# Turning the last half batch's row maxima ahead of the second value product

### Which function is being tuned?

```python
q = (x @ W_q).reshape(b, n, HEADS, DIM_HEAD)
k = (context @ W_k).reshape(b, j, HEADS, DIM_HEAD)
v = (context @ W_v).reshape(b, j, HEADS, DIM_HEAD)
sim = jnp.einsum('bihd,bjhd->bhij', q, k) * scale
sim = jnp.where(mask[:, None, None, :], sim, max_neg)
attn = jax.nn.softmax(sim, axis=-1)
out = jnp.einsum('bhij,bjhd->bihd', attn, v).reshape(b, n, INNER)
return out @ W_o + b_o
...
x = x + jnp.tanh(g_xattn[0]) * _L0_xattn_ref(_layernorm(x, axis=-1), ctx_768, mask_BxS2_bk0, ...)
x = x + jnp.tanh(g_ffn[0]) * _L0_ffn_ref(_layernorm(x, axis=-1), L0_ffn_W1, L0_ffn_b1, ...)
```

### Which lines change?

In step 12, the first of the last batch, the two uses of `bank_misc` change places: the turn of the last half batch's maxima stands directly behind pair 12's scores, and the second product for the values follows it. Before, the values stood behind the scores and the turn at the end of the step, behind pair 11's attend. Since ScalarE takes its list from the same function, it now copies both between pair 12's two exponentials, the maxima first. The other batches are as they were.

```diff
             if k == 0:
-                uses += [("scores", ("values", b, 1)), ("maxima", ("max", b, 1))] if here else []
+                rows_first = [("scores", ("max", b, 1)), ("scores", ("values", b, 1))]
+                values_first = [("scores", ("values", b, 1)), ("maxima", ("max", b, 1))]
+                uses += (rows_first if b == last else values_first) if here else []
```

### What does the profiler show before the change?

The page is one execution under the profiler, slowest core; times in us unless marked ns, Lnnn a source line. Parts: engine busy times, 40 slices in busy tenths (PEclk is TensorE's granted clock), DMA queues, the critical chain, the costliest instruction groups (busy, mean ns, idle before and its releaser), DMA issues.

```text
span 151.9 us, 3521 instructions
## 1 busy us (share of the span) xinstructions
PE 136.2 (90%) x1203; PEld 112.5 (74%) x1203; DVE 89.9 (59%) x236; ACT 75.1 (49%) x185; POOL 65.4 (43%) x86
## 2 busy tenths in 40 slices
PE   5979868989999999999999899796959999999940
PEld 5958657758767877779666577485949999999940
DVE  0596985786658975789784675966711343433210
ACT  1545626667676466673647536201016555665700
POOL 7763003667863313333165333726400444554460
PEclk9999999999999999999999999999599999999995
DMA  4950000693945929669569450111143452000000
GB/s 125 234 151 0 5 1 0 221 289 120 325 103 195 306 74 310 165 165 286 144 195 289 99 184 0 37 39 69 69 121 115 136 137 85 9 25 29 19 0 0
DMA packets 20852, 18.52 MB, mean 122 GB/s; under 512 B 2915, under 2 KB 19088, under 8 KB 20836
## 3 DMA queue, kind: packets, MB, share of 16 engines
q1 hardware_dynamic: 18340, 15.94, 37.1%
q0 software_dynamic: 864, 1.58, 3.2%
q10 hardware_dynamic: 1632, 0.79, 2.1%
HBM read 8.10 MB, written 10.59 MB: 123 GB/s over the span
## 4 chain that ended last, share of the span: by engine, by line
PE 73%; DVE 9%; DMA 9%; issue 3%; ACT 2%; POOL 2%; SPq 0%; ACTq 0%; POOLq 0%
PE bank_pv L1080 9%; PE banks_s L1062 7%; PE banks_s L1232 5%; PE banks_s L1055 4%; PE bank_pv L1232 4%; PE bank_q L1248 4%; PE bank_misc L1248 4%; PE bank_misc L1093 4%; PE bank_pv L1084 4%; DMA wq_sb<-in_L_xattn_W_q_dram 3%; PE banks_s L1020 3%; PE banks_s L1024 3%; DVE maxima L708 2%; PE bank_misc L976 2%; PE bank_q L976 2%
## 5 line engine op out<-in xcount | busy, mean ns | idle before, releaser
L438 POOL TENSOR_TENSOR p_sum<-probs 128x512 f32<-128x512 f32 x16 | 20.7, 1291 | 41.8 <-ACT probs L563 35.9
L563 ACT ACTIVATE probs<-banks_s,mask_bias 128x512 f32<-128x512 f32 x32 | 21.3, 685 | 10.2 <-PE banks_s L1062 10.2
L708 DVE TENSOR_REDUCE maxima<-banks_s 128x4 f32<-128x1024 f32 x16 | 19.6, 1223 | 10.7 <-PE banks_s L1024 10.5
L1080 PE MATMUL bank_pv<-probs,v_sb 128*64 128x256 f32 x128 | 17.3, 392 | 0.0
L494 POOL DMA_INDIRECT out_dram<-a_place,probs x7 | 7.5, 1067 | 16.7 <-DVE a_place L936 16.7
L932 DVE COPY w_tile<-w_sb 128x516 f32 x15 | 6.4, 430 | 13.3 <-issue 7.9
L612 ACT ACTIVATE xsT<-banks_s 128x128 f32<-128x128 f32 x15 | 4.1, 277 | 20.0 <-PE banks_s L1222 20.0
L1080 PEld LDWEIGHTS bank_pv<-probs,v_sb 128*64 128x64 f32 x128 | 7.7, 136 | 4.5 <-ACT probs L563 0.4
L533 ACT ACTIVATE qk_hi<-bank_q 128x512 fp32r<-128x512 f32 x13 | 7.8, 598 | 5.3 <-PE bank_q L978 5.2
L702 DVE TENSOR_TENSOR qk_lo<-bank_q,qk_hi 128x512 fp32r<-128x512 f32 x13 | 8.9, 687 | 2.4 <-ACT qk_hi L533 2.1
L1055 PE MATMUL banks_s<-neg_rows,first_rows 64*128 64x512 f32 x32 | 8.0, 493 | 2.4 <-DVE maxima L708 1.4
(11 more groups left out here) (223 smaller groups left out, 339.4 us busy)
## 6 DMA issues: line engine op xcount, KB each, us to landing
routed<-pad SPq DMA_DIRECT2D x13, 642.5 KB, 6.8
w_sb<-in_L_ffn_W_dram SPq DMA_DIRECT2D x4, 768.0 KB, 6.9
rows<-routed SPq DMA_DIRECT2D x8, 128.5 KB, 2.1
w_sb<-in_L_ffn_W_dram SPq DMA_DIRECT2D x2, 512.0 KB, 5.5
probs<-routed SPq DMA_DIRECT2D x6, 128.5 KB, 2.2
x_sb<-in_x_dram SPq DMA_DIRECT2D x2, 256.0 KB, 4.7
ctx_sb<-in_ctx_dram ACTq DMA_DIRECT2D x2, 192.0 KB, 5.0
wq_sb<-in_L_xattn_W_q_dram ACTq DMA_DIRECT2D x1, 256.0 KB, 4.8
```

Source lines behind the costliest of these rows:

```text
L438: pool.tensor_tensor(p_sum[:, n % 2, :], probs[:, n % 2, 0, :], probs[:, n % 2, 1, :], ALU.add)\
L563: act.activation(probs[:, n % 2, jb, :].rearrange("p (k n) -> p k n", k=2), banks_s2[:, :, jb * S:(jb + 1) * S], ACT.Exp, bias=mask_bias[: ...
L708: dve.tensor_reduce(maxima[:, b, 2 * hp:2 * hp + 2, :].rearrange("p h n -> p (h n)"), banks_max(m)[:, :, :].rearrange("p k (n j) -> p (k n ...
L1080: pe.matmul(dst[DH * k:DH * (k + 1), 0:S], v_sb[:, b % 2, jb, h * DH:(h + 1) * DH], probs[:, n % 2, jb, k * S:(k + 1) * S], start=(jb == 0 ...
```

### What were the times without the change?

| what | us |
|---|---|
| median of three runs | 154.34 |
| lowest and highest | 154.05, 155.11 |
| the profiled execution's own time | 153.7 |
| its span | 151.9 |
| TensorE matmul busy | 136.2 (90%) |
| VectorE busy | 89.9 (59%) |
| ScalarE busy | 75.1 (49%) |
| GpSimd busy | 65.4 (43%) |
| TensorE's share of the chain that ended last | 73% |

### Did it help?

The kernel needs nearly the same time, 0.49% more.

The changed kernel takes 155.11 us in the median of 20 runs, the kernel before 154.33 us in 20 runs on the same chip. The ratio is 1.0049 with an interval of 1.0027 to 1.0071, which is 0.76 us slower. All ratios here leave out the slow executions, those over 1.5% above the fastest of the same kernel, and so differ a little from the quotients of the medians. The profiled execution took 155.18 us with a span of 153.4 us, against 153.7 and 151.9 before.

The account below looks back on a forecast made before the run. The prediction took TensorE to be dense around the change, idle only 0.58 us ahead of pair 14's scores, with no slack behind them. Its sum was 154.34 + 1.1 - 0.58 = 154.9 us, range 154.2 to 155.6.

Parts of the forecast that it names:

- The new stall: Pair 12's values wait for ScalarE to empty the shared bank, starting 1.27 us later; pair 13's scores shift 1.1 us.
- The old wait: TensorE's 0.58 us idle ahead of pair 14's scores goes away, as the rows start 1.7 us earlier, landing near 84.5.
- The way to a better time that the prediction named: ScalarE takes the maxima without the stall reaching pair 13's scores; only the 0.58 us is left, giving 153.8 us.

### Why the time was predicted right, and one of its two terms was wrong

The prediction was 154.9 us for a kernel that took 155.11, 0.56 us slower where 0.76 was measured (ratio 1.0049, 1.0027 to 1.0071). It reached that by two terms, and only one of them held. That the number came out so near is in part luck: up to pair 14's scores the trace lost 1.55 us and not the forecast 0.5.

**The new stall: right.** It said that the values must now wait until ScalarE has emptied the bank, behind the first exponential, and that pair 13's scores start about 1.1 us later. The wait in the trace is 0.81 us. Measured from pair 12's scores, TensorE is ready for pair 14's after 8.14 us in place of 7.25, so the term is 0.89 us, a little less than forecast. Two runs price it alone: with three experts' weights held back in both orders, the new order was 0.9 us slower than the old one (154.81 against 153.88 us), with no wait for the rows in either.

**The old wait: wrong.** It said that the row transfer starts 1.7 us earlier, lands near 84.5 us, and that the 0.58 us wait ahead of pair 14's scores goes away. It did start 1.97 us earlier, but landed at 87.69 us in place of 86.23, and the wait grew to 1.24 us (0.87 in a second trace). The step that failed was to take the 3.01 us of the transfer in the trace before as its own time and carry it to an earlier start. From the start of its second issue it took 6.44 us there, and it takes 1.8 us where neither stores nor weights are open beside it.

**The main cause of the outcome** is this late landing. The rows that pair 14's scores need land at 87.69 us in place of 86.23, although they were issued 1.97 us earlier. Pair 14's scores start when the rows land, whatever the values did before, so in the changed kernel the stall of 0.81 us lies hidden in the wait. A kernel with the new order but a bank of its own for the turned maxima has no stall, and it took 157.25 us, 1.2% more than before. It waited 1.69 us for the rows, and the granted clock then fell to 1.2 GHz, at which 16 projections took 3.31 us in place of 2.05.

**Why the rows are late.** The rows' transfers finish only just behind GpSimd's two indirect stores of token rows, issued at 78 and 80 us on another queue: 0.3 to 0.4 us behind them in the trace of before and in that of the changed kernel. Those stores land late while the experts' weights are moved. They took 6.3 us to land before and 7.7 us after, because the change also brought the last two experts' weights, issued behind the rows, from 83.90 to 81.93 us, on top of the three experts' weights and the stores still under way. Three edits of the changed kernel, each of them alone, took the wait away and left the same 8.1 us between pair 12's and pair 14's scores in place of 9.4:

| kernel | distance between these scores, us | wait for the rows, us | stores' landing, us | rows' landing after their second issue, us | ratio to before |
|---|---|---|---|---|---|
| the kernel before | 7.83, again 7.95 | 0.58, again 0.70 | 6.3, again 6.3 | 3.0, again 3.1 | 1 |
| changed, no edit | 9.38, again 9.00 | 1.24, again 0.87 | 7.7, again 7.2 | 6.4, again 6.1 | 1.0049, again 1.0008 |
| changed, three experts' weights held back | 8.07 | none | 3.4 | 1.8 | 1.0009 |
| changed, last two experts' weights held | 8.07 | none | 6.1 | 4.7 | 0.9980 |
| changed, the stores two steps later, no weight moved | 8.06 | none | 3.4 | 2.1 | 0.9989 |

The last line settles what the rows wait behind: it is the stores, slowed by the weights, and not the weights of their own queue alone. Nor is it a lack of free transfer engines alone: with the last two experts' weights held, the engines moved nothing from 84 to 86 us (a busy share of 0.00), and yet the second store was reported as landed only at 86.2 us and the rows by 86.48.

The Trainium skill, page "DMA: Bandwidth & Descriptors", section "Queues, rings and completion order", says that a transfer's semaphore increment lands only after every earlier write of that transfer engine, across its queues. By that rule a 4 KB transfer inherits the lateness of any store that its engines still have open, and the traces agree: the rows landed at 86.23 behind stores at 85.9, at 87.69 behind stores at 87.3, and just behind them again over the idle engines above. How much of the delay is this order, and how much the load that the stores put on the engines, no run measures apart.

The kernel before suffered from it too. With the three experts' weights held back, the old order ran 153.88 us, ratio 0.9952 (0.9918 to 0.9987), and waited for no row. The way to a better time that the prediction named, 0.5 us faster with no stall and no row wait, was reached with the own bank and the three experts' weights held back together: 153.75 us, ratio 0.9944 (0.9905 to 0.9983). The interval does not tell it from the old order with these weights held back.

**What stays open.** The two profiles differ by 1.55 us up to pair 14's scores, and those of the two kernels profiled a second time, on two chips, by 9.00 - 7.95 = 1.05 us. The medians differ by only 0.78 us, and by 0.3 us (154.89 against 154.57) on another chip, where the interval of 0.9974 to 1.0041 holds no change as well. Half-speed stretches of TensorE fall differently in each execution; the trace of the kernel before in which one lay on the first expert tiles was 1.2 us longer behind the attention than the other. That blurs the medians; whether it also takes back part of the loss, no run here shows. The three edits that remove the wait show it in the traces; in the times it is weaker, as on one chip the changed kernel took 154.61 us with the last two experts' weights held and 154.89 us without the edit, with ratios to before whose intervals overlap. So the prediction's number was right with a wrong term in it: a wait that it removed stayed, and the times did not show all that the traces add up to.

### What carries over to other kernels?

A small transfer that the critical path waits for has no fixed landing time: before moving it, look at which large loads, and which stores of other engines, are still under way at its new place, and at what is issued behind it. Moving one link of a chain also moves what the queue holds behind that link; here the rows, issued 1.97 us earlier, landed 1.46 us later. And removing one wait can lengthen the next: in the one trace with a bank of its own for the maxima, TensorE's idle time grew to 1.69 us and its granted clock then fell, so that the wait was paid for twice.

### What did the runs show of the hardware that was not expected?

- A 4 KB transfer issued by SyncE (two such fill the rows) landed from 1.8 to 6.4 us after the start of its issue, by what other transfers were open. It was still open through 2 us in which the transfer engines moved nothing, and landed just behind two stores of GpSimd's queue.
- Two indirect stores of GpSimd took 3.3 to 3.5 us to land where no weights were moved beside them, and 6.0 to 7.8 us beside loads of 1.5 to 2.5 MB.
- An idle time of 1.69 us in a dense stretch of TensorE that ended at 88.39 us was followed by a granted clock of 0.57 from 90 to 94 us, in one trace; idle times of 1.24 and 0.87 us at the same place were followed by full clock there.
